# Attention takes centred tokens, with their inverse deviation applied later

## The chip, the cores and the metric

The kernel runs on all 8 cores of one Trainium2 chip. The cores come in pairs: each pair takes one of the four sequences, and each core of a pair owns 512 of its 1024 tokens (every second group of 32). There is no exchange between cores. The metric is the device time of the slowest core, in microseconds. TensorE, VectorE (DVE), ScalarE (ACT) and GpSimd (POOL) run their own instruction streams and meet through semaphores.

## The reference

```python
x = x + 0.5 * ffn(layernorm(x))
x = x + attention(layernorm(x))        # 16 heads of 64, causal, with distance slopes
x = x + 0.5 * ffn(layernorm(x))

# attention(x), which normalises its input once more:
xn = (x - mean) * rsqrt(var + 1e-5) * gamma
q, k, v = heads of xn @ w_q, xn @ w_kv
k, v = two null keys, two null values of each head, put ahead of k, v
q = q / max(|q|, 1e-12) * q_scale      # k likewise
sim = 8 * q @ k^T - slope * |distance|, masked
out = softmax(sim) @ v @ w_out

# ffn(x): groups of 32 tokens; each of 32 x 4 experts takes the token with the
# largest logit of a group, relu(token @ W1 + b1) @ W2 + b2 goes back to that token
```

All is computed in float32; some matmuls split an operand into a high and a low part and add three products.

## The kernel before

The program is a chain of three blocks with barriers between: the first feed-forward part on 8 tiles of 128 tokens, the attention, and the second feed-forward part on the core's own 4 tiles. The change lies in the attention block, `attention()`.

*Its prologue.* VectorE aggregates the token statistics, and `rsqrt` makes the inverse deviation `rstd` in eight steps that each wait for the one before. VectorE and ScalarE then write the normalised tokens `zn`, 4 tiles each; TensorE turns them (the turning of the tokens, into two PSUM banks), ScalarE writes the high part `xh`, VectorE the low part `xl`. TensorE also multiplies the null keys into the query weights, and runs `keep_clock` fillers, which are products of the identity that nobody reads, ahead of and behind the turnings. A float32 product is two matmul records in the trace.

*Its loop.* The 16 heads are 8 pairs. `QOt.p` and `QXu.p` are projections: they make the queries and keys of pair p and the values of pair p-1, for own tiles (QO) and for two foreign tiles (QX). I call QO0.p to QX1.p the projections of step p. ScalarE copies their values into `v` and their queries and keys into `vectors` (steps QOc, QXc). The squares of `vectors` (`SQ`: on VectorE for pair 0, on GpSimd from pair 1 on) are reduced by VectorE (`RS`), limited from below (`RM`, the limiter), and turned into inverse norms: for pair 0 by VectorE's `rsqrt`, later by GpSimd (`NW`). The normalising products (`NM`) give `unit`, in groups 0 (queries), 1 and 2 (keys). `Cg.p` turns a group on TensorE, `Ch` and `Cl` write high and low parts, `Stc.p` are the scores of query tile t, `SM` adds the distances and takes the maximum, `EX` is the exponential, `T` and `Tc` turn the probabilities and copy them, `PV` multiplies them with the values, `Y` with the output weights. `NV` is the product of the null keys' weights with the tokens and, before, the product of the null values (`nvb`, placed in block-diagonal form) with the output weights.

*What sets the order.* Four texts, `PE_ORDER`, `ACT_ORDER`, `DVE_ORDER` and `POOL_ORDER`, list the steps of each engine one after the other; an engine runs its list in this order and waits at a step until its operands are there. `BANKS` maps each step that writes PSUM to one of 7 banks. Where two steps share a bank, the second waits until the copies of the first have freed it: bank 2 is shared by QO2 and C1, bank 4 by QX1 and C2, bank 3 by QX0 and the second bank of S10, the first scores product.

## Time and profile before

| | us |
|---|---|
| median of 3 runs | 256.23 |
| lowest, highest | 254.92, 258.61 |
| the profiled execution's own time | 256.81 |
| its span (slowest core, core 7) | 255.0 |
| span of the other cores | 250.3 to 253.7 |

The profile is of core 7. Its times run from the first instruction; what lies around the span, 1.8 us, is start and end of the program. Over the span TensorE is busy for 93%, VectorE for 74%, ScalarE for 63%, GpSimd for 38%; the attention block is about 48 to 225 us of it. A row of a timeline gives the start, the time from the first to the end of the last of the merged instructions, the engine, the line, the operation, out<-in, the count, and in brackets the idle time ahead of it with what ended it.

### The profile page before, as it was taken

Reading aid. Unit: us, or ns where it says so; the run is one execution under the profiler, and the core shown is the slowest. Engines: PE = TensorE matmul, PEld = TensorE weight load, DVE = VectorE, ACT = ScalarE, POOL = GpSimd, SP = SyncE. Lnnn points to the kernel's source line nnn. Section 1 sums busy time; section 2 is a strip of 40 time slices with the busy share of each in tenths; the row PEclk is TensorE's granted clock in tenths of the full one; section 3 lists DMA queues with packets and bytes.
Section 4 is the critical chain, followed back from the end, with each engine's and each line's share of the span. In section 5 each row is a group of like instructions: output and inputs, shape, how many; then the busy total and the mean of one; then the engine's idle time right before and its main releaser. Section 6 shows DMA issues by size and latency. Waiting matters only on the chain. (4 is left out here: it accounts for less than half of the span.)

```text
span 255.0 us, 7503 instructions; the slowest of 8 cores (250.3 to 255.0 us)
## 1 busy us (share of the span) xinstructions
PE 236.6 (93%) x2845; PEld 210.6 (83%) x2845; DVE 189.4 (74%) x523; ACT 160.1 (63%) x423; POOL 98.1 (38%) x261
## 2 busy tenths in 40 slices
PE   6988969899798999999999999999999999977995
PEld 6956868789786988989988988988979889765893
DVE  4466545857869789988969799788989798365443
ACT  2424853286567959948949948948948768314321
POOL 8701756100839466564147237549046001000000
PEclk9999979979989999999999999999999999999999
DMA  6998440000000000000000000000000000000001
GB/s 148 295 326 293 101 155 0 4 0 3 0 0 1 3 1 3 1 3 1 3 3 0 3 3 3 4 0 3 0 3 3 1 3 0 3 0 4 4 3 44
DMA packets 3220, 9.06 MB, mean 36 GB/s; under 512 B 496, under 2 KB 2416, under 8 KB 2800
## 3 DMA queue, kind: packets, MB, share of 16 engines
q1 hardware_dynamic: 3184, 8.58, 11.1%
q8 instruction: 23, 0.38, 0.6%
q14 instruction: 13, 0.11, 0.1%
HBM read 8.31 MB, written 0.26 MB: 34 GB/s over the span
## 5 line engine op out<-in xcount | busy, mean ns | idle before, releaser
L990 ACT ACTIVATE a_prob<-a_prob,a_neg_max 128x1024 f32<-128x1024 f32 (+3 forms) x64 | 53.3, 837 | 23.4 <-DVE a_neg_max L1118 23.4
L1118 DVE CUSTOM_DVE_ANT_0 a_prob<-a_ring,dist,a_null_min 128x512 f32<-128x512 f32 (+1 forms) x64 | 44.7, 740 | 8.1 <-PE a_ring L847 7.6
L855 PE MATMUL a_ring<-ident,a_prob 128*128 128x128 f32 x320 | 42.8, 275 | 0.0
L873 PE MATMUL a_outT<-a_probT,a_v 128*64 128x128 f32 x640 | 38.9, 275 | 0.0
L873 PEld LDWEIGHTS a_outT<-a_probT,a_v 128*64 128x64 f32 x640 | 34.6, 137 | 4.2 <-issue 3.2
L855 PEld LDWEIGHTS a_ring<-ident,a_prob 128*128 128x128 f32 x320 | 35.5, 140 | 2.9 <-issue 1.7
L762 POOL TENSOR_TENSOR a_square<-a_vectors 128x512 f32<-128x512 f32 x21 | 21.6, 1040 | 24.7 <-ACT a_vectors L1011 17.1
L983 ACT COPY a_probT<-a_ring 128x512 f32<-128x512 f32 (+1 forms) x56 | 27.7, 554 | 4.1 <-PE a_ring L855 3.9
L82 PE MATMUL f_ps<-ident 128*128 128x128 f32 x150 | 22.8, 306 | 4.1 <-POOL ident L1333 2.2
L82 PEld LDWEIGHTS f_ps<-ident 128*128 128x128 f32 x150 | 20.7, 216 | 5.7 <-POOL ident L1333 2.2
L904 PE MATMUL a_ring<-wh,a_xh 128*128 128x256 f32 (+2 forms) x72 | 24.5, 341 | 0.0
L1104 DVE COPY a_probT<-a_ring 128x512 f32<-128x512 f32 (+1 forms) x40 | 22.1, 575 | 2.9 <-PE a_ring L855 2.6
L738 POOL TENSOR_TENSOR a_unit<-a_vectors,a_rnorm 128x512 f32<-128x512 f32 x22 | 22.5, 1043 | 1.7 <-POOLq L68 1.1
L906 PE MATMUL a_ring<-wh,a_xl 128*128 128x256 f32 (+2 forms) x72 | 22.0, 306 | 0.0
L905 PE MATMUL a_ring<-wl,a_xh 128*128 128x256 f32 (+2 forms) x72 | 22.0, 306 | 0.0
L1118 DVE CUSTOM_DVE_ANT_0 a_prob<-a_ring,dist,a_half_min 128x512 f32<-128x512 f32 (+1 forms) x32 | 20.8, 672 | 1.3 <-PE a_ring L847 0.9
L843 PE MATMUL a_ring<-a_kh,a_qh 64*128 64x512 f32 (+1 forms) x96 | 19.9, 409 | 0.7 <-DVE a_neg_max L1118 0.5
L261 PE MATMUL f_ps<-hb,w 128*128 128x128 f32 x128 | 17.4, 295 | 3.0 <-issue 2.5
L261 PEld LDWEIGHTS f_ps<-hb,w 128*128 128x128 f32 x128 | 16.1, 206 | 3.6 <-issue 2.5
L847 PE MATMUL a_ring<-a_kh,a_ql 64*128 64x512 f32 (+1 forms) x96 | 17.3, 352 | 0.0
L845 PE MATMUL a_ring<-a_kl,a_qh 64*128 64x512 f32 (+1 forms) x96 | 17.3, 352 | 0.0
L339 DVE TENSOR_TENSOR f_R<-f_ps,b 128x256 f32<-128x256 f32 (+1 forms) x15 | 8.2, 550 | 11.5 <-PE f_ps L261 11.4
(183 smaller groups left out, 467.3 us busy)
## 6 DMA issues: line engine op xcount, KB each, us to landing
w<-in_W SPq DMA_DIRECT2D x2, 2048.0 KB, 12.4
w_all<-in_w_qkv SPq DMA_DIRECT2D x1, 1728.0 KB, 20.8
x<-in_x SPq DMA_DIRECT2D x2, 256.0 KB, 3.3
...
```

What stands on the lines that cost most here:

```text
L82: nc.tensor.matmul(out, ident[:, :], ident[:, :], start=True, stop=True)
L261: ins = nc.tensor.matmul(r_bank(j)[:, P * k:P * k + P], w2[:, e, :], h, start=True, stop=True)
L738: ops.tensor_tensor(unit[:, g, :, :, :], vectors[pair % 2][:, g, :, :, :], rnorm[:, g, :, :].unsqueeze(3).to_broadcast([P, 4, 2, DH]), ALU ...
L855: ins = nc.tensor.transpose(bank[:, P * (j % 4):P * (j % 4) + P], prob[t][:, h, P * j:P * j + P], ident[:, :])
L873: ins = nc.tensor.matmul(outT[own[h], P * t:P * t + P], v[pair % 3][:, j, own[h]], probT[t][:, h, P * j:P * j + P], start=(j == 0), stop=( ...
L904: nc.tensor.matmul(out, xh[:, c], high, start=True, stop=False)
L905: nc.tensor.matmul(out, xh[:, c], low, start=False, stop=False)
L906: ins = nc.tensor.matmul(out, xl[:, c], high, start=False, stop=True)
L983: nc.scalar.copy(probT[t][:, h, c:e], bank[:, 0:e - c]).then_inc(freed[k], 1)
L990: nc.scalar.activation(p, p, ACT.Exp, bias=neg_max[a][:, t, h:h + 1], scale=-1.0, accum_out=row_sum[a][:, t, h:h + 1]).then_inc(exp_done[t ...
L1104: nc.vector.tensor_copy(probT[t][:, h, c:e], bank[:, 0:e - c]).then_inc(freed[k], 1)
L1118: nc.vector.tensor_tensor_reduce(out=prob[t][:, h, first:end], in0=bank[:, 0:end - first], in1=dist[:, N - wide(t) + first:N - wide(t) + e ...
```

## The change

- The eight steps of `rstd` leave the prologue's start. The tokens `zn` are centred only (VectorE takes tiles 0 to 3 and 7, ScalarE 4 to 6), and the eight steps run on VectorE behind the low parts `xl`, ahead of the loop's list.
- Since the tokens keep their scale, queries and keys are normalised as before, but the limiter's constant 1e-24 becomes a tensor `limit`, 1e-24 times the variance, which GpSimd makes in three products. The limiter takes the maximum of two tensors.
- The values are multiplied with `rstd` as they are copied from PSUM: each plain copy of an own tile becomes a scaled one, and the one copy of a QX step becomes two.
- The null values are placed by two copies (one for each head of the pairs) instead of 16, into `probT` instead of `prob`. Their product with the output weights leaves `NV` and stands behind the turnings of the tokens, in the place of six filler products.
- All four order texts are written anew; `BANKS` stays. Semaphores are renamed and merged.

```diff
@@ PE_ORDER
-    QO0.0 QO2.0 QO1.0 QO3.0 QX0.0 QX1.0 QO0.1 QX0.1 QO2.1 QO3.1 QO1.1 QX1.1 NV.0 QO2.2 QX1.2 C0.0 QX0.2 C1.0 C2.0
...
+    QO2.0 QO3.0 QX1.0 QO1.0 QO0.0 QX0.0 QO3.1 QO1.1 QO0.1 QX0.1 QX1.1 QO2.1 NV.0 QO1.2 QX1.2 QO2.2 QO3.2 QO0.2 C0.0
+    C1.0 C2.0 QX0.2 S10.0 S30.0 S31.0 QX0.3 S20.0 S00.0 T301.0 QO1.3 S21.0 QX1.3 QO0.3 QO2.3 T311.0 T000.0 QO3.3
...
+        limit = sb("limit", [P, 3, 4, 2])
...
         zn = prob[SLOTS - 1][:, 0, :].rearrange("p (t d) -> p t d", t=NK)
-        nvb = prob[SLOTS - 1][:, 1, :].rearrange("p (m s c) -> p m s c", m=HP, s=4)
+        nvb_flat = probT[SLOTS - 1][:, :, :].rearrange("p h c -> p (h c)")
+        nvb = nvb_flat[:, 0:HP * P].rearrange("p (m s c) -> p m s c", m=HP, s=4)
+        nvb_diagonal = nvb_flat[:, 0:HP * (P + 4)].rearrange("p (m r) -> p m r", m=HP)[:, :, 0:P].rearrange("p m (s w) -> p m s w", s=4)
         ring = [ctx.enter_context(nc.psum_tensor(f"a_ring{k}", [P, 4 * P], F32)) for k in range(RING)]
...
         def _(pool):
-            nc.gpsimd.memset(null_keys[:, :, :], 0.0).then_inc(null_keys_zeroed, 1)
-            nc.gpsimd.memset(nvb, 0.0).then_inc(nvb_zeroed, 1)
+            nc.gpsimd.memset(null_keys[:, :, :], 0.0).then_inc(nulls_zeroed, 1)
+            nc.gpsimd.memset(nvb, 0.0).then_inc(nulls_zeroed, 1)
+            pool.wait_ge(var_ready, 1)
+            nc.gpsimd.tensor_scalar(limit[:, 0, :, :], var[:, 0:SLOTS].unsqueeze(2).to_broadcast([P, SLOTS, 2]), 1e-24, None, ALU.mult).then_inc(limit_ready, 1)
+            in_keys = limit[:, 1:3, :, :].rearrange("p g (s o) h -> p (g s) o h", o=2)
+            for o in range(2):
+                ins = nc.gpsimd.tensor_scalar(in_keys[:, :, o, :], var[:, SLOTS * o:SLOTS * o + SLOTS].unsqueeze(2).to_broadcast([P, SLOTS, 2]), 1e-24, None, ALU.mult)
+            ins.then_inc(limit_ready, 1)
             for s, pair in pool_order:
...
             def null_part():
-                pe.wait_ge(nvb_ready, 1)
-                for m in range(HP):
-                    ins = nc.tensor.matmul(outT[:, 3 * P:4 * P], nvb[:, m, :, :], wo[:, m, :], start=(m == 0), stop=(m == HP - 1))
                 width = 2 * NULL * HP
...
             for q in range(NK // 4):
-                pe.wait_ge(zn_ready[q], 1)
+                pe.wait_ge(zn_ready[q], 1 + q)
                 for t in range(4):
...
                 ins.then_inc(zT_full, 1)
-            keep_clock(nc, ident, ring[spare][:, 0:P], 6)
+            pe.wait_ge(nvb_ready, 1)
+            for m in range(HP):
+                nc.tensor.matmul(outT[:, 3 * P:4 * P], nvb[:, m, :, :], wo[:, m, :], start=(m == 0), stop=(m == HP - 1))
             last_values = [s for s, pair in pe_order if s[0] == "PV" and pair == HP - 1][-1]
...
                     if pair:
-                        ins = nc.scalar.copy(v[(pair - 1) % 3][:, 2 * t, :], bank[:, 0:P])
+                        act.wait_ge(rstd_ready, 1)
+                        ins = nc.scalar.activation(v[(pair - 1) % 3][:, 2 * t, :], bank[:, 0:P], ACT.Copy, scale=rstd[:, t:t + 1])
                     if pair < HP:
...
                     if pair:
-                        ins = nc.scalar.copy(v[(pair - 1) % 3][:, 4 * u + 1:4 * u + 4:2, :], by_tile[:, :, 0, :])
+                        act.wait_ge(rstd_ready, 1)
+                        for i in range(2):
+                            t = 2 * u + i
+                            ins = nc.scalar.activation(v[(pair - 1) % 3][:, 2 * t + 1, :], by_tile[:, i, 0, :], ACT.Copy, scale=rstd[:, SLOTS + t:SLOTS + t + 1])
                     if pair < HP:
...
             act.wait_ge(null_full, 1)
-            act.wait_ge(null_keys_zeroed, 1)
+            act.wait_ge(nulls_zeroed, 1)
             keys = outT[:, 0:ROWS].rearrange("p (h c) -> p h c", c=4)[:, :, 0:4:2].rearrange("p (m h) c -> p m h c", h=2)
...
             ins.then_inc(null_keys_ready, 1)
+            act.wait_ge(nulls_zeroed, 2)
+            values = outT[:, 2 * P:2 * P + ROWS].rearrange("p (m h c) -> p m h c", h=2, c=4)[:, :, :, 1:4:2]
+            for h in range(2):
+                ins = nc.scalar.copy(nvb_diagonal[DH * h:DH * h + DH, :, :, 2 * h:2 * h + 2], values[DH * h:DH * h + DH, :, h, :].unsqueeze(2).to_broadcast([DH, HP, 4, 2]))
+            ins.then_inc(nvb_ready, 1)
             act.wait_ge(nm_ready, 1)
-            for t in range(NK // 2, NK):
+            for t in range(NK // 2, NK - 1):
                 ins = nc.scalar.activation(zn[:, t, :], x[:, t, :], ACT.Identity, bias=nm[:, t - NK // 2:t - NK // 2 + 1])
-            ins.then_inc(zn_centred, 1)
-            act.wait_ge(nvb_zeroed, 1)
-            values = outT[:, 2 * P:2 * P + ROWS].rearrange("p (h c) -> p h c", c=4)[:, :, 1:4:2]
-            def place_values(m):
-                for h in range(2):
-                    ins = nc.scalar.copy(nvb[DH * h:DH * h + DH, m, :, 4 * m + 2 * h:4 * m + 2 * h + 2], values[DH * h:DH * h + DH, 2 * m + h, :].unsqueeze(1).to_broadcast([DH, 4, 2]))
-                return ins
-            for m in range(HP // 2):
-                place_values(m)
-            act.wait_ge(zn_centred, 1)
-            act.wait_ge(rstd_ready, 1)
-            for t in range(NK // 2, NK):
-                ins = nc.scalar.activation(zn[:, t, :], zn[:, t, :], ACT.Copy, scale=rstd[:, t:t + 1])
             ins.then_inc(zn_ready[1], 1)
...
                 nc.scalar.activation(in_key_order(xh, q), by_slot(ring[turning[q]]), ACT.Copy, scale=gcol[:, 0:1]).then_inc(high_made, 1)
-            for m in range(HP // 2, HP):
-                ins = place_values(m)
-            ins.then_inc(nvb_ready, 1)
             def scale_last_head(act):
...
                     dve.wait_ge(reduced, pair + 1)
-                    nc.vector.tensor_scalar(norm2[pair % 2][:, :, :, :], norm2[pair % 2][:, :, :, :], 1e-24, None, ALU.max).then_inc(limited, 1)
+                    dve.wait_ge(limit_ready, 2)
+                    nc.vector.tensor_tensor(norm2[pair % 2][:, :, :, :], norm2[pair % 2][:, :, :, :], limit[:, :, :, :], ALU.max).then_inc(limited, 1)
                     if pair == 0:
...
                     nc.vector.bn_stats(bn_next[:, t, :], x[:, t, :])
-            aggregate(nc, dve, step, NK, bn, mv)
-            nc.vector.tensor_scalar(var[:, :], mv[:, :, 1], 1.0 + EPS, EPS * EPS, ALU.mult, ALU.add).then_inc(step, 1)
+            for t in [*range(NK // 2, NK), *range(NK // 2)]:
+                ins = nc.vector.bn_aggr(mv[:, t, :], bn[:, t, :])
+                if t == NK - 1:
+                    ins.then_inc(means, 1)
+            ins.then_inc(means, 1)
+            dve.wait_ge(means, 1)
             nc.vector.tensor_scalar(nm[:, :], mv[:, NK // 2:NK, 0], -1.0, None, ALU.mult).then_inc(nm_ready, 1)
-            dve.wait_ge(step, 1).then_inc(step, -1)
-            rsqrt(nc, dve, step, rstd[:, :], var[:, :], tmp[:, :], tmp2[:, :])
-            dve.sem_inc(rstd_ready, 1)
+            dve.wait_ge(means, 2)
             for t in range(NK // 2):
-                ins = nc.vector.tensor_scalar(zn[:, t, :], x[:, t, :], mv[:, t, 0:1], rstd[:, t:t + 1], ALU.subtract, ALU.mult)
+                ins = nc.vector.tensor_scalar(zn[:, t, :], x[:, t, :], mv[:, t, 0:1], None, ALU.subtract)
             ins.then_inc(zn_ready[0], 1)
+            ins = nc.vector.tensor_scalar(zn[:, NK - 1, :], x[:, NK - 1, :], mv[:, NK - 1, 0:1], None, ALU.subtract).then_inc(zn_ready[1], 1)
+            nc.vector.tensor_scalar(var[:, :], mv[:, :, 1], 1.0 + EPS, EPS * EPS, ALU.mult, ALU.add).then_inc(var_ready, 1)
             dve.wait_ge(null_wh_ready, 1)
...
                 nc.vector.scalar_tensor_tensor(in_key_order(xl, q), by_slot(ring[turning[q]]), gcol[:, 0:1], in_key_order(xh, q).bitcast(F32), ALU.mult, ALU.subtract).then_inc(tokens_ready, 1)
+            dve.wait_ge(var_ready, 1)
+            rsqrt(nc, dve, step, rstd[:, :], var[:, :], tmp[:, :], tmp2[:, :])
+            dve.sem_inc(rstd_ready, 1)
             for s, pair in dve_order:
...
```

How the change moves instructions is shown for three places; `[waits ...]` names the semaphores that a row waits for, and a tile's number stands behind its name. First TensorE, from the null weights to the first projection, before:

```order
L950 MATMUL a_ring3<-a_null_keys,wqT 128x4 [waits a_null_keys_ready]
L950 MATMUL a_ring3<-a_null_keys,wqT 128x4 x7
L82 MATMUL a_ring0<-ident 128x128 x6
L956 MATMUL a_ring5<-ident,a_prob3 128x128 [waits a_zn_ready0]
L956 MATMUL a_ring5<-ident,a_prob3 128x128 x3
L956 MATMUL a_ring4<-ident,a_prob3 128x128 [waits a_zn_ready1]
L956 MATMUL a_ring4<-ident,a_prob3 128x128 x3
L82 MATMUL a_ring0<-ident 128x128 x6
L904 MATMUL a_ring6<-wh,a_xh 128x256 [waits a_tokens_ready]
```

and now:

```order
L956 MATMUL a_ring3<-a_null_keys,wqT 128x4 [waits a_null_keys_ready]
L956 MATMUL a_ring3<-a_null_keys,wqT 128x4 x7
L82 MATMUL a_ring0<-ident 128x128 x6
L962 MATMUL a_ring5<-ident,a_prob3 128x128 [waits a_zn_ready0]
L962 MATMUL a_ring5<-ident,a_prob3 128x128 x3
L962 MATMUL a_ring4<-ident,a_prob3 128x128 [waits a_zn_ready1]
L962 MATMUL a_ring4<-ident,a_prob3 128x128 x3
L966 MATMUL a_outT<-wo,a_probT3 128x128 [waits a_nvb_ready]
L966 MATMUL a_outT<-wo,a_probT3 128x128 x7
```

The second six fillers are gone, and the eight products of the null values stand in their place, with a wait on the null values ahead of them.

VectorE from the low parts of the tokens to the first reduction, before:

```order
L1234 SCALAR_TENSOR_TENSOR a_xl<-a_ring,small,a_xh 128x4x128 [waits a_high_made] x2
L1154 TENSOR_TENSOR a_square<-a_vectors 128x2x128 [waits a_freed6]
L1154 TENSOR_TENSOR a_square<-a_vectors 128x2x128 [waits a_freed2]
L1154 TENSOR_TENSOR a_square<-a_vectors 128x2x128 [waits a_freed1]
L1154 TENSOR_TENSOR a_square<-a_vectors 128x2x128 [waits a_freed0]
L1154 TENSOR_TENSOR a_square<-a_vectors 128x2x128 [waits a_freed3]
L1154 TENSOR_TENSOR a_square<-a_vectors 128x2x128 [waits a_freed4]
L1143 TENSOR_REDUCE a_norm<-a_square 128x8 [waits a_first_squared]
```

and now (`a_tmp`, `a_tmp2` and `a_rstd` are the tiles of the eight steps):

```order
L1238 SCALAR_TENSOR_TENSOR a_xl<-a_ring,small,a_xh 128x4x128 [waits a_high_made] x2
L42 TENSOR_SCALAR a_rstd<-a_var 128x8 [waits a_var_ready]
L43 SCALAR_TENSOR_TENSOR a_tmp<-a_rstd 128x8 [waits a_step]
L44 TENSOR_TENSOR a_tmp<-a_tmp,a_var 128x8 [waits a_step]
L45 SCALAR_TENSOR_TENSOR a_rstd<-a_tmp,a_rstd 128x8 [waits a_step]
L48 SCALAR_TENSOR_TENSOR a_tmp<-a_rstd 128x8 [waits a_step]
L49 TENSOR_TENSOR a_tmp<-a_tmp,a_var 128x8 [waits a_step]
L50 SCALAR_TENSOR_TENSOR a_tmp<-a_tmp 128x8 [waits a_step]
L51 SCALAR_TENSOR_TENSOR a_rstd<-a_tmp,a_rstd 128x8 [waits a_step]
L1153 TENSOR_TENSOR a_square<-a_vectors 128x2x128 [waits a_step,a_freed2]
L1153 TENSOR_TENSOR a_square<-a_vectors 128x2x128 [waits a_freed0]
L1153 TENSOR_TENSOR a_square<-a_vectors 128x2x128 [waits a_freed4]
```

The eight steps stand between the low parts of the tokens and the six squares, three of which are shown.

ScalarE from the vector copy of QO2 of step 2, which waits for the normalising product, to that of QX0, before:

```order
L1011 COPY a_vectors<-a_ring 128x2x128 [waits a_normed2,a_normed0]
L1020 COPY a_v<-a_ring 128x2x128 [waits a_full4]
L1025 COPY a_vectors<-a_ring 128x2x128 [waits a_normed2]
L1032 CAST a_qh<-a_ring 128x512 [waits a_full5]
L1034 ACTIVATE a_kh<-a_ring,key_scale 128x512 [waits a_full2]
L1034 ACTIVATE a_kh<-a_ring,key_scale 128x512 [waits a_full4]
L1020 COPY a_v<-a_ring 128x2x128 [waits a_full3]
L1025 COPY a_vectors<-a_ring 128x2x128 [waits a_normed1]
```

and now:

```order
L1020 COPY a_vectors<-a_ring 128x2x128 [waits a_normed2,a_normed0]
L1032 ACTIVATE a_v<-a_ring,a_rstd 128x128 [waits a_rstd_ready,a_full4]
L1032 ACTIVATE a_v<-a_ring,a_rstd 128x128
L1037 COPY a_vectors<-a_ring 128x2x128 [waits a_normed2]
L1044 CAST a_qh<-a_ring 128x512 [waits a_full5]
L1014 ACTIVATE a_v<-a_ring,a_rstd 128x128 [waits a_rstd_ready,a_full1]
L1020 COPY a_vectors<-a_ring 128x2x128 [waits a_normed1,a_normed0]
L1046 ACTIVATE a_kh<-a_ring,key_scale 128x512 [waits a_full2]
L1046 ACTIVATE a_kh<-a_ring,key_scale 128x512 [waits a_full4]
L1032 ACTIVATE a_v<-a_ring,a_rstd 128x128 [waits a_rstd_ready,a_full3]
L1032 ACTIVATE a_v<-a_ring,a_rstd 128x128
L1037 COPY a_vectors<-a_ring 128x2x128 [waits a_normed1]
```

A projection's copies (QO1 of step 2, bank 1) now stand between the queries' and the keys' copies, each QX has two scaled copies where one plain copy was, and the last copy here, QX0's, is what frees bank 3 for the first scores, which on TensorE now follow QX0 directly.

## Rows read from the trace of the kernel before

**Rows 1.** The cores: us from first to last instruction, mean granted TensorE clock.

```profile
core 5: 250.6 us, clock 1.000
core 7: 255.0 us, clock 0.980
```

**Rows 2.** Stretches, core 7: length, busy PE PEld DVE ACT POOL, PEclk, DMA.

```profile
68.00:72.00 4.00, 2.91 (x14) 2.91 (x15) 4.00 (x5) 1.51 (x4) 1.56 (x3) 0.66 0.00 0
...
80.00:200.00 120.00, 119.98 (x1300) 107.98 (x1302) 105.10 (x280) 94.73 (x250) 62.07 (x154) 1.00 0.01 2
```

**Rows 3.** Timeline of TensorE, core 7, from the null weights to the block's end.

```profile
51.02 1.86 PE L82 MATMUL a_ring<-ident 128*128 128x128 f32 x12
53.39 1.97 PE L956 MATMUL a_ring<-ident,a_prob 128*128 128x128 f32 x8 [0.51 <-DVE a_prob L1227]
55.15 1.72 PE L82 MATMUL a_ring<-ident 128*128 128x128 f32 x12
56.63 0.36 PE L904 MATMUL a_ring<-wh,a_xh 128*128 128x256 f32 x1
...
63.01 1.95 PE L936 MATMUL a_outT<-wo,a_prob 128*128 128x128 f32 x16
...
69.09 1.00 PE L915 MATMUL a_ring<-ident,a_unit 128*128 128x128 f32 x4 [1.55 <-DVE a_unit L738]
...
74.45 0.50 PE L843 MATMUL a_ring<-a_kh,a_qh 64*128 64x512 f32 x2
...
222.52 1.83 PE L82 MATMUL a_outT<-ident 128*128 128x128 f32 x14
```

**Rows 4.** Timeline of VectorE, core 7, from the eight steps to the reductions.

```profile
49.61 0.17 DVE L42 TENSOR_SCALAR a_rstd<-a_var 128x8 int32<-128x8 int32 x1
...
52.22 1.12 DVE L1227 TENSOR_SCALAR a_prob<-x,a_mv,a_rstd 128x128 f32<-128x128 f32 x4 [0.24 <-DVEq L39]
...
55.27 1.60 DVE L1234 SCALAR_TENSOR_TENSOR a_xl<-a_ring,small,a_xh 128x512 fp32r<-128x512 f32 x2 [1.33 <-ACT a_xh L1067]
57.77 1.43 DVE L1154 TENSOR_TENSOR a_square<-a_vectors 128x256 f32<-128x256 f32 x4 [0.90 <-ACT a_vectors L1011]
...
60.48 1.87 DVE L1143 TENSOR_REDUCE a_norm<-a_square 128x8 f32<-128x512 f32 x3
```

**Rows 5.** Timelines of VectorE and GpSimd, core 7, around the inverse norms.

```profile
62.39 0.18 DVE L1166 TENSOR_SCALAR a_norm<-a_norm 128x24 f32<-128x24 f32 x1
...
63.94 0.88 DVE L48 SCALAR_TENSOR_TENSOR a_tmp<-a_rnorm 128x24 f32<-128x24 f32 x1
...
67.46 2.20 DVE L738 TENSOR_TENSOR a_unit<-a_vectors,a_rnorm 128x512 f32<-128x512 f32 x2 [0.24 <-DVEq L39]
...
63.74 3.11 POOL L762 TENSOR_TENSOR a_square<-a_vectors 128x512 f32<-128x512 f32 x3 [14.30 <-ACT a_vectors L1011]
```

**Rows 6.** Timeline of ScalarE, core 7, copies out of PSUM.

```profile
60.19 0.27 ACT L1005 COPY a_v<-a_ring 128x128 f32<-128x128 f32 x1 [0.20 <-PE a_ring L906]
60.36 0.38 ACT L1011 COPY a_vectors<-a_ring 128x256 f32<-128x256 f32 x1
...
63.34 0.42 ACT L1020 COPY a_v<-a_ring 128x256 f32<-128x256 f32 x1
63.60 0.43 ACT L1025 COPY a_vectors<-a_ring 128x256 f32<-128x256 f32 x1
...
66.40 1.15 ACT L1090 ACTIVATE a_nvo<-a_outT,blk 128x128 f32<-128x128 f32 x4
67.41 0.29 ACT L1005 COPY a_v<-a_ring 128x128 f32<-128x128 f32 x1
...
72.26 1.41 ACT L1034 ACTIVATE a_kh<-a_ring,key_scale 128x512 fp32r<-128x512 f32 x2 [1.55 <-PE a_ring L915]
```

**Rows 7.** Timeline of TensorE, core 5, from C0 to the first scores.

```profile
66.34 0.66 PE L915 MATMUL a_ring<-ident,a_unit 128*128 128x128 f32 x4 [1.55 <-DVE a_unit L738]
...
70.14 0.50 PE L843 MATMUL a_ring<-a_kh,a_qh 64*128 64x512 f32 x2
```

More of the change, by code:

```diff
@@ L501 @@
+    T311.5 C2.6 T211.5 T200.5 T201.5 T100.5 PV3.5 S30.6 S31.6 T010.5 T110.5 PV2.5 S10.6 S20.6 S00.6 PV1.5 PV0.5 S21.6
+    T301.6 T300.6 T311.6 T000.6 T310.6 Y.5 T210.6 C0.7 T010.6 C2.7 T100.6 C1.7 PV3.6 T211.6 T110.6 T201.6 T200.6 S30.7
+    S10.7 S31.7 PV2.6 S20.7 S00.7 PV0.6 PV1.6 T310.7 T300.7 T311.7 S21.7 Y.6 T301.7 T000.7 T010.7 T100.7 T210.7 PV3.7
+    T201.7 T110.7 T200.7 T211.7 PV0.7 PV1.7 PV2.7 Y.7
 """
 ACT_ORDER = """
-    QOc0.0 QOc2.0 QOc1.0 QOc3.0 QXc0.0 QXc1.0 QOc0.1 QOc2.1 QOc1.1 QOc3.1 QXc1.1 QXc0.1 NV.0 QOc2.2 QXc1.2 Ch0.0 Ch1.0
@@ new lines @@
+    EX31.1 O.0 EX00.1 Tc301.1 QOc0.4 EX01.1 EX21.1 Tc300.1 QOc2.4 EX10.1 QOc1.4 EX11.1 Ch2.2 Ch0.2 Ch1.2 EX20.1
+    Tc211.1 Tc100.1 Tc110.1 NE.1 Tc210.1 Tc201.1 EX31.2 O.1 EX30.2 EX00.2 QXc0.4 QOc3.4 EX10.2 QXc1.4 QOc1.5 EX11.2
+    EX21.2 Tc301.2 QOc3.5 EX01.2 QOc0.5 QOc2.5 Ch0.3 QXc1.5 Tc100.2 Ch1.3 QXc0.5 EX20.2 Tc300.2 Tc110.2 Ch2.3 NE.2
+    Tc211.2 Tc201.2 Tc210.2 EX30.3 EX31.3 O.2 EX11.3 Tc301.3 EX01.3 EX00.3 EX10.3 QXc1.6 EX21.3 QOc3.6 QOc2.6 EX20.3
+    Ch0.4 QOc1.6 QOc0.6 Ch1.4 QXc0.6 Ch2.4 Tc300.3 Tc100.3 Tc110.3 Tc211.3 Tc201.3 Tc210.3 NE.3 EX30.4 EX31.4 EX11.4
@@ new lines @@
+    O.3 EX00.4 Tc301.4 EX10.4 EX20.4 EX21.4 EX01.4 QOc1.7 QOc2.7 Tc300.4 QOc3.7 Ch0.5 Ch1.5 QXc1.7 QOc0.7 Tc211.4
+    Tc110.4 Tc201.4 NE.4 Tc100.4 Ch2.5 Tc210.4 QXc0.7 EX31.5 O.4 EX30.5 EX10.5 QOc2.8 QXc0.8 Tc301.5 EX01.5 EX00.5
+    EX21.5 QXc1.8 QOc0.8 QOc3.8 EX20.5 QOc1.8 Ch1.6 Tc300.5 Ch0.6 Ch2.6 EX11.5 Tc100.5 Tc210.5 Tc211.5 Tc201.5 NE.5
+    Tc110.5 EX31.6 EX30.6 O.5 EX00.6 Tc301.6 EX21.6 EX01.6 Tc300.6 EX10.6 EX20.6 EX11.6 Ch0.7 Ch1.7 Ch2.7 Tc100.6
+    Tc210.6 Tc110.6 Tc211.6 Tc201.6 NE.6 EX30.7 EX31.7 O.6 EX00.7 Tc300.7 EX01.7 EX10.7 EX21.7 Tc301.7 EX11.7 EX20.7
@@ new lines @@
+    SM010.0 SM211.0 SM201.0 Tc000.0 Tc311.0 Tc310.0 RS.2 Cl0.1 Cl1.1 Tc010.0 Cl2.1 RM.2 ND.1 Tc200.0 SM300.1 SM310.1
+    SM301.1 TR.0 SM311.1 SM100.1 SM200.1 SM110.1 SM000.1 SM010.1 SM210.1 SM201.1 SM211.1 Yd0.0 Tc311.1 Tc000.1 Yd1.0
+    ND.2 Tc310.1 RS.3 Tc010.1 RM.3 Cl0.2 Cl1.2 Cl2.2 Tc200.1 SM310.2 SM300.2 SM311.2 SM301.2 SM110.2 SM100.2 SM000.2
+    SM210.2 TR.1 SM200.2 SM010.2 SM211.2 SM201.2 Yd0.1 Tc000.2 Yd1.1 RS.4 RM.4 Tc010.2 Cl0.3 ND.3 Tc310.2 Cl1.3
+    Tc311.2 Cl2.3 Tc200.2 SM300.3 SM310.3 SM301.3 SM311.3 TR.2 SM110.3 SM100.3 SM000.3 SM010.3 SM210.3 SM200.3 SM211.3
@@ L539 @@
+    NM2.6 NM0.6 NM1.6 NU.6 SQ2.7 NP.4 SQ0.7 NA.5 SQ1.7 NW.7 TS.5 NM0.7 NM1.7 NP.5 NM2.7 NA.6 NU.7 TS.6 NP.6 NA.7 TS.7
     NP.7
@@ L633, in attention @@
         zn_ready = [sem(f"zn_ready{q}") for q in range(2)]
-        zn_centred = sem("zn_centred")
+        means = sem("means")
+        var_ready = sem("var_ready")
+        limit_ready = sem("limit_ready")
         nm_ready = sem("nm_ready")
@@ L970, in _ @@
                     pe.wait_ge(freed[k], fill_count[k])
-                    nc.tensor.matmul(ring[k][:, :], nullT[:, :], nvo[:, :, :], start=True, stop=True).then_inc(null_out, 1)
+                    nc.tensor.matmul(ring[k][:, :], nullT[:, :], nvo[:, :, :], start=True, stop=True).then_inc(null_last, 1)
             keep_clock(nc, ident, outT[:, 0:P], 7)
```

78 lines of the change are left out of this document (28 added, 50 removed).

## The prediction

> **What bounds the kernel now.** I read the cores first. The slowest core spans 255.0 us, core 5 250.6; the profiled execution took 256.81 us, so 1.8 us lie around the span, and it stands 0.58 us above the median of 256.23 [rows 1]. The reader is to see that the core with the granted clock below 1 is the slower one. Then the stretches: from 80 to 200 us TensorE is busy for 119.98 of 120 us, while ScalarE is idle for 25.3 us of it [rows 2]. There every matmul stands in one line, and what another engine saves or loses costs nothing as long as the operands come in time. So I cut the time in two: everything up to the first scores product of head pair 0 (74.45), and the 148.07 us from there to the 14 filler matmul records that close the block at 222.52 [rows 3]. Both order lists put the same TensorE work ahead of the first scores product: the projections of steps 0, 1 and 2, the null products, and the three turnings C of pair 0. So the second piece stays at 148.07 us if nothing makes TensorE wait, and the forecast is a forecast of when 74.45 moves. For this I followed the timelines of TensorE, VectorE and ScalarE over 48 to 75 us.
>
> **The front.** Before, the eight steps of the inverse deviation run from 49.61 to 52.22, 2.61 us [rows 4], and the turnings of the tokens wait for what follows. But TensorE waited only 0.51 us for them: until 52.88 (51.02 + 1.86) it did the 12 filler records behind the null weights, which the change keeps [rows 3]. Without the eight steps the four centrings (1.12 us, [rows 4]) can start where the steps did and end at about 50.7, 2 us before TensorE is free. So of 2.61 us the turnings gain 0.5.
>
> Behind the turnings stood 12 filler records; from their start (55.15) to the first projection (56.63) went 1.48 us, 0.12 each [rows 3]. Now the 16 records of the null values' product stand there: 4 more, 0.5 us. The first projection comes at 56.63 - 0.5 + 0.5 = 56.6: unmoved. The 16 records leave their old place at 63.01 [rows 3], where TensorE soon has a hole of 1.55 us ahead of 69.09 anyway; that only widens the hole.
>
> **Where the eight steps go.** They now stand on VectorE behind the low halves of the tokens and ahead of the first squares. The low halves end at 55.27 + 1.60 = 56.87 [rows 4], now 0.5 earlier, 56.4; plus 2.61 is 59.0. Before, the first square ran at 57.77, and six squares, paced by ScalarE's copies, ended when the reductions began, 60.48. Now the copies are there first and the six run in a row, at 1.43 / 4 = 0.36 us: 59.0 + 2.15 = 61.1, so the reductions begin 0.6 us later. The bounds: 0, where a slow clock on TensorE delays the copies by as much, and 1.2 (59.0 against 57.77), if all the lateness is passed on. I take 0.6, which is the sum itself.
>
> **The inverse norms.** Between the limiter at 62.39 and the normalising product at 67.46 lie 5.07 us, of which three steps take about 0.9 us, as the one at 63.94, instead of 0.18: each ends as one of GpSimd's three squares of pair 1 ends, 3.11 us from 63.74 [rows 5]. GpSimd may start these only when the reductions are over, which now comes at 60.48 + 1.87 + 0.6 = 62.95, and the copies it needs are there by then; so limiter and squares start together. If the limiter slips in first, three steps fall under the squares (63.1 to 66.2) and five, at (63.94 - 62.39) / 5 = 0.31 us, follow: with the 0.24 us ahead of the product it starts at about 68.1, 0.65 late. If the limiter is held too, six follow, and it is 1.0 late. The limiter now reads two tiles instead of one and a constant; in the old trace it never ran beside a square, so both ends stay. I take 0.65, because the limiter follows the reductions on its own engine. The Trainium skill (SBUF — State Buffer, § SBUF: two separate sides) says that a VectorE operation with two SBUF inputs and a GpSimd operation exclude each other for a whole instruction; by that the new limiter waits out a square if the square is first, and the sum below would be 0.35 us higher. The trace agrees in the step of 0.88 us.
>
> The turning C of pair 0 group 0, at 69.09 before [rows 3], is then at 69.75.
>
> **From there to the first scores.** Before, this took 5.36 us: TensorE, at half clock after its hole (0.66 over 68 to 72, [rows 2]), still had four projections of step 2 to do. Now three of them stand ahead of C, in the hole. What ends last is ScalarE, because the first scores fill the bank of the last projection, whose copy stands behind both key copies. ScalarE's chain from C's release: a vector copy 0.26 (63.60 less 63.34), two scaled value copies and their vectors, the queries' copy 0.70, as each of the two key copies of its size (1.41 for both), one more scaled copy and its vectors, the two key copies, and two scaled copies and vectors. A scaled copy costs 0.25 us from start to start (66.40 to 67.41 for four) where a plain one of this size costs 0.17 (60.19 to 60.36) [rows 6]. The sum: 0.26 + 0.76 + 0.70 + 0.51 + 1.41 + 0.76 = 4.4 us. The first scores start at 69.75 + 4.4 = 74.15, 0.3 us earlier. On core 5, whose clock never falls, the old way took 3.80 us (66.34 to 70.14, [rows 7]); there the first scores come 0.65 + 4.4 - 3.8 = 1.25 later, but that core has 4.4 us in hand against the slowest [rows 1].
>
> **Inside the loop.** Each pair's value copies cost ScalarE more: four copies by 0.25 - 0.17 = 0.08 and two, now split in two, by 0.50 - 0.26 = 0.24 (63.34 to 63.60 before): 0.8 us a pair, 6.4 us in eight. It is covered by the 25.3 us of idle time, 3.9 us in each 18.5 us of a pair [rows 2]. The new limiter is one small VectorE operation for another, 0.18 to 0.88 [rows 5]. The three products for the limits on GpSimd have no row before; whatever they take, from 0 to three times a square's 1.04, lies in its 14.3 us of idle time ahead of 63.74 [rows 5]. The two wide copies of null values, 0.17 to 0.59 each by the plain copies next to them in size [rows 6], stand ahead of ScalarE's centrings, whose tokens the turnings need only after 52.9. These three covers hide 6.4, up to 3.1 and up to 1.2 us. Of the added waits, TensorE's on the null values holds up all projections, but these copies end well before the turnings; ScalarE's on the inverse deviation holds up its vector copies and with them GpSimd's squares, but the deviation is there at 59.0 and the first value copy was due at 60.19 [rows 6]; VectorE's on the limits comes some 10 us after they are made. All three cost 0.
>
> **The sum**: 256.81 - 0.3 + 0 = 256.5 us, with 255.4 to 258.5 for this case: 1.1 below if late copies cover the eight steps (0.6) and the 0.5 us at the turnings are kept; 1.0 above with the limiter held (0.35) and the reductions late by 1.2 instead of 0.6, and another 1.0 above because the runs shown lie 1.3 below and 2.4 above their median themselves.
>
> **The rivals.** *The removed pieces pay in full.* The eight steps (2.61) and the 16 records (1.95, [rows 3]) leave the path: 256.8 - 4.6 = 252.2. It needs VectorE to be waiting when the eight steps come; the 0.90 us of wait ahead of the first square [rows 4] speaks for a part of it, and the 2.61 us against the rest. Faster by over 2% would need a clock that stays up on the slowest core too.
>
> *ScalarE becomes the one that frees the banks late*, in the loop. Price up to 6.4 us: 256.5 + 6.4 = 262.9, slower. It decides where a scaled copy frees a bank later than TensorE comes back to it; TensorE's idle time of 0.02 us in 120 says that no bank is late now, and 3.9 us a pair says that there is room, but not where.
>
> *The wider hole pulls the clock down further.* TensorE's hole ahead of C, 1.55 us, grows by the 1.95 us of the 16 records and the 0.65 us by which C is late, less the three projections moved in: to something between 1.55 and 4.15. After the old hole core 7 lost 4 us x 0.34 = 1.4 us of work by 72 [rows 2], which in the new order ScalarE's chain would hide; if the low clock now reaches past the first scores, the loss comes on top: 256.5 + 1.4 = 257.9. Against it: the scores of pair 0 wait for VectorE there, and hide a part. The Trainium skill (TensorE: Matmul & The Clock Gate, § What's actually happening) says that being throttled is the default and activity lifts it, which is the direction of this rival; the fall after the hole agrees.
>
> *The inverse deviation is not really off the path*, only moved along it: that is the forecast.
>
> **How the numbers follow.** Forecast 0.66, the clock 0.13, paid in full 0.12, ScalarE late 0.09. Two per cent, 5.1 us, is about what a measurement of this kernel can tell from no change: below 251.1 lies a quarter of the full payment, 0.03; above 261.4 most of ScalarE's case, 0.07; between them 0.90. The range for 8 in 10 goes from 252.9 to 260.0: it holds the forecast, the clock's case, the ScalarE case where it is paid by half, and some of the full payment.
>
> **What would show it.** The first projection within 0.5 us of its old place from the block's start; VectorE with no wait between the low halves and the reductions; the first C after a wider hole and 0.3 to 1.0 us later; ScalarE without idle time from C to the first scores; TensorE without idle time from 80 us on, and 148 us from first scores to the closing fillers. I am wrong if TensorE shows waits on ScalarE's value copies in the loop, if the 148 us change by over 1.5, or if the first scores come 2 us earlier.

## The result, and the profile after

The changed kernel took 261.61 us (median of 4 runs, 260.81 to 261.90), the kernel before beside it 257.10: a ratio of 1.016, 95% interval 1.011 to 1.021. It is slower by 1.6%, where 256.5 us was forecast and 260.0 was the end of the range. The ratios here and below compare executions in which no die ran at a low clock and which lie within 1.5% of their kernel's fastest. The profiled execution took 260.81 us, 4.0 more than that of before.

The cores of the changed kernel (span, mean granted clock) answer to [rows 1]: core 3 is the slowest, and no core is near the 250.6 us that core 5 had.

```profile
core 0: 256.6 us, clock 0.993
...
core 3: 258.9 us, clock 0.972
core 4: 257.1 us, clock 0.987
```

The stretches of core 3, in the columns of [rows 2]: at half clock (1.2 of 2.4 GHz) all through 72 to 76, where core 7 was at 0.92 before, and TensorE no longer fully busy in the loop (119.10 of 120 us).

```profile
68.00:72.00 4.00, 3.00 (x16) 2.58 (x17) 4.00 (x5) 3.02 (x9) 1.47 (x3) 0.76 0.00 0
72.00:76.00 4.00, 2.93 (x15) 2.34 (x15) 1.95 (x5) 2.27 (x8) 1.54 (x7) 0.50 0.00 0
...
80.00:200.00 120.00, 119.10 (x1274) 104.88 (x1273) 102.97 (x274) 97.15 (x257) 62.79 (x154) 1.00 0.01 2
```

TensorE's timeline on core 3 answers to [rows 3]: the token turnings, the null values' product, the first projection, the first turning of pair 0, the first scores, the closing fillers.

```profile
52.84 1.12 PE L962 MATMUL a_ring<-ident,a_prob 128*128 128x128 f32 x8
53.79 1.95 PE L966 MATMUL a_outT<-wo,a_probT 128*128 128x128 f32 x16
55.50 0.36 PE L913 MATMUL a_ring<-wh,a_xh 128*128 128x256 f32 x1
...
69.00 2.37 PE L924 MATMUL a_ring<-ident,a_unit 128*128 128x128 f32 x12 [2.81 <-DVE a_unit L741]
...
73.72 0.80 PE L852 MATMUL a_ring<-a_kh,a_qh 64*128 64x512 f32 x2 [1.07 <-ACT a_vectors L1037]
...
225.58 1.60 PE L82 MATMUL a_outT<-ident 128*128 128x128 f32 x12
```

The reader is to see two things: the hole ahead of 69.00 is 2.81 us where it was 1.55, and from 73.72 to 225.58 go 151.86 us where 148.07 went before. That second piece is what I had called fixed. I cut every core's time at the same places (block start: the first null key's turning):

| us | start to first scores | to the closing fillers | to the end |
|---|---|---|---|
| before, core 5 (clock never low) | 23.41 | 147.99 | 32.5 |
| before, core 7 (slowest) | 25.97 | 148.07 | 32.5 |
| after, core 0 (clock not low in the block) | 24.31 | 150.72 | 32.7 |
| after, core 3 (slowest) | 26.40 | 151.86 | 33.3 |

On the slowest core: 0.43 + 3.79 + 0.8, less 1.16 by which its block began earlier (47.32 against 48.48), make the 3.9 us of the span. On all eight cores the middle piece was 148.0 to 148.1 before; now it is 150.7 and 150.9 on the two whose clock stays up there (0, 1) and 151.9 to 152.0 on the six that fall to half clock at 68 to 77. So it holds **two losses: 2.7 us on all cores, and 1.2 more on six**. The 0.8 at the end is the issue of the last output transfer, 1.18 us on core 3 and 0.39 on core 7. With plain copies and with the old orders (below) it differed from core to core again, 0.39 to 1.18; in the other variants it was 0.39 on nearly all cores. Why stays open.

Where do 2.7 us sit, when the list of TensorE's waits on core 3 from 80 us on shows one wait on ScalarE? (Columns: us in total, times, longest.)

```profile
PE a_ring L864 <- ACT a_vectors L1020: 0.5, 1, 0.5
```

That wait, with the records around it (T is L864, a turning C is L924), and ScalarE's timeline over the same stretch:

```profile
123.31 0.28 PE L915 MATMUL a_ring<-wh,a_xl 128*128 128x256 f32 x1
124.12 0.85 PE L864 MATMUL a_ring<-ident,a_prob 128*128 128x128 f32 x6 [0.53 <-ACT a_vectors L1020]
124.80 0.60 PE L924 MATMUL a_ring<-ident,a_unit 128*128 128x128 f32 x4
```

```profile
122.25 0.45 ACT L1014 ACTIVATE a_v<-a_ring,a_rstd 128x128 f32<-128x128 f32 x1
122.51 0.45 ACT L1020 COPY a_vectors<-a_ring 128x256 f32<-128x256 f32 x1
...
123.26 0.45 ACT L1014 ACTIVATE a_v<-a_ring,a_rstd 128x128 f32<-128x128 f32 x1
123.51 0.46 ACT L1020 COPY a_vectors<-a_ring 128x256 f32<-128x256 f32 x1
123.76 0.48 ACT L1014 ACTIVATE a_v<-a_ring,a_rstd 128x128 f32<-128x128 f32 x1
```

ScalarE runs from copy to copy; the vector copy at 123.51 frees the bank that the T at 124.12 needs, and scaled copies stand ahead of it at 0.26 us from start to start. The bracket shows 0.53 us of idle time, but from start to start 0.81 went by where 0.12 is usual for that record: the loss is 0.69. A matmul's record is 0.28 long while the next starts 0.11 to 0.12 later, so a wait below some 0.16 us leaves no idle time at all. The Trainium skill (Perfetto Trace Analysis, § Summary: the profiler window per engine type) says that TensorE's recorded end is an estimate; the records agree. So TensorE's busy share could not show me the slack, or now the loss. I therefore counted waits from start to start: the time beyond the usual one between two records of these kinds, where ScalarE's was the last semaphore to come. Such a count is an estimate, good to some tenths of a us, as it depends on what is taken as usual.

### The profile page after: what moved, and what is told of

The parts are those of the page before. It is cut to its first block and busy times, and to the rows that moved or that the text cites. A ratio compares the mean times of both kernels' runs of the same rounds, so it can differ in the third digit from the quotient of the medians.

```text
span 258.9 us, 7530 instructions; the slowest of 8 cores (256.6 to 258.9 us)
## 1 busy us (share of the span) xinstructions
PE 237.5 (92%) x2833; PEld 208.5 (81%) x2833; DVE 189.7 (73%) x524; ACT 162.5 (63%) x420; POOL 98.3 (38%) x264
## 5 line engine op out<-in xcount | busy, mean ns | idle before, releaser
L998 ACT ACTIVATE a_prob<-a_prob,a_neg_max 128x512 f32<-128x512 f32 (+3 forms) x64 | 53.4, 839 | 23.0 <-DVE a_neg_max L1117 23.0
L864 PE MATMUL a_ring<-ident,a_prob 128*128 128x128 f32 x320 | 43.0, 276 | 0.5 <-ACT a_vectors L1020 0.5
L864 PEld LDWEIGHTS a_ring<-ident,a_prob 128*128 128x128 f32 x320 | 35.3, 141 | 4.6 <-issue 2.2
L991 ACT COPY a_probT<-a_ring 128x512 f32<-128x512 f32 (+1 forms) x56 | 28.4, 590 | 4.4 <-PE a_ring L864 4.3
L82 PE MATMUL f_ps<-ident 128*128 128x128 f32 x150 | 21.8, 296 | 4.1 <-POOL ident L1340 2.1
L82 PEld LDWEIGHTS f_ps<-ident 128*128 128x128 f32 x150 | 19.7, 207 | 5.7 <-POOL ident L1340 2.1
L852 PE MATMUL a_ring<-a_kh,a_qh 64*128 64x512 f32 (+1 forms) x96 | 20.8, 426 | 1.8 <-ACT a_vectors L1037 1.1
L924 PE MATMUL a_ring<-ident,a_unit 128*128 128x128 f32 x96 | 14.5, 281 | 2.8 <-DVE a_unit L741 2.8
```

What stands on the lines that cost most here:

```text
L82: nc.tensor.matmul(out, ident[:, :], ident[:, :], start=True, stop=True)
L864: ins = nc.tensor.transpose(bank[:, P * (j % 4):P * (j % 4) + P], prob[t][:, h, P * j:P * j + P], ident[:, :])
L991: nc.scalar.copy(probT[t][:, h, c:e], bank[:, 0:e - c]).then_inc(freed[k], 1)
L998: nc.scalar.activation(p, p, ACT.Exp, bias=neg_max[a][:, t, h:h + 1], scale=-1.0, accum_out=row_sum[a][:, t, h:h + 1]).then_inc(exp_done[t ...
```

## The experiments

The pieces below are as in the table, on cores at full clock unless said.

**Which half of the change costs in the loop?** Three kernels: plain value copies; the changed kernel with the old orders; the kernel before with the new orders.

```diff
-act.wait_ge(rstd_ready, 1)
-ins = nc.scalar.activation(v[...][:, 2 * t, :], bank[:, 0:P], ACT.Copy, scale=rstd[:, t:t + 1])
+ins = nc.scalar.copy(v[...][:, 2 * t, :], bank[:, 0:P])
...
-for i in range(2): ins = nc.scalar.activation(v[...][:, 2 * t + 1, :], ..., scale=rstd[...])
+ins = nc.scalar.copy(v[...][:, 4 * u + 1:4 * u + 4:2, :], by_tile[:, :, 0, :])
```

> The changed kernel, but the values are copied from PSUM unscaled and by the old copies (one plain copy for a foreign step instead of two scaled ones), so the values lack their inverse deviation. In the changed kernel 150.7 us (cores whose clock stays up there) lie between the first scores and the closing fillers, before it was 148.05. Theory A, the scaled copies make ScalarE late: that piece falls back to 148.0 to 148.6, and the time by about 2.5 us to some 259. Theory B, the new order of the steps is what costs: it stays at 150.2 to 150.8 and the time within 1 us of 261.6. Half clock after the first turnings (theory C) is not touched: up to that place the cores are as in the changed kernel but for 0.3 us, which two plain copies before the first scores save.

Measured: 148.5 us in the loop on the four cores whose clock was up after the first scores, 149.7 to 149.8 on the four at half clock: theory A, and the 1.2 us of the half clock stay. 259.51 us, ratio 1.007 (1.003 to 1.010) instead of 1.016. Ahead of the loop the plain copies saved 0.57 us instead of the expected 0.3: on core 5 the first scores came 3.68 us behind the first turning, in the changed kernel 4.25.

Old orders, everything else as changed (the four `..._ORDER` texts replaced):

> The changed kernel with the four order lists of the kernel before; scaled copies, limits, null values and the place of the eight steps stay as changed. Theory A: the piece from first scores to closing fillers is 150 us or more, since ScalarE has the same work. Theory B: it is 148.0 to 148.4. Theory C, the wide hole ahead of the first turning is what brings the long stretch of half clock: four projections stand behind the first turning again, the hole is about 4 us where it was 2.8, and cores at half clock after it are as many as in the changed kernel (six of eight) or more. Time by A 261 to 263, by B 257 to 260.

Measured: 151.1 to 151.3 on all eight cores; the two executions in the ratio took 264.0 and 264.7 us, above A's 263, ratio 1.025 (1.015 to 1.035). Theory A again, and the old lists suit the scaled copies worse than the new. The hole ahead of the first turning was 3.7 to 4.7 us, and all eight cores fell to half clock, five inside it and three at its end. On all of them the clock was up again before the first scores, so the 151.1 to 151.3 hold none of it.

The kernel before with the new orders:

> The kernel before with the four order lists of the changed kernel, plain copies and the eight steps ahead of the turnings. Theory A: first scores to closing fillers 148.0 to 148.6, as the copies are the old ones, and the time within 1.5 us of the kernel before. Theory B: 150 to 151 and 2 to 3 us slower. The hole ahead of the first turning is filled with three projections but loses nothing of the null values' product, so it should be about 0.9 us shorter than in the changed kernel (1.5 to 2), and by theory C fewer cores fall to half clock there than six.

Measured: 148.4 to 148.5 on all cores, ratio 0.999 (0.995 to 1.004). The orders by themselves cost 0.4 us in the loop, the scaled copies the other 2.25. On cores at full clock, from the block's start to the closing fillers: 171.4 us before (core 5), 171.7 with the new orders (core 6), 172.2 with all of the change but the scaled copies (core 5), 175.0 with all of it (core 0). So of 3.6 us the scaled copies are 2.8. The hole that I expected at 1.5 to 2 us was gone: TensorE goes from the last projection to the first turning without idle time, and no core fell there. On core 6, the null values' product, the last projection record, and the turning:

```profile
60.78 1.95 PE L936 MATMUL a_outT<-wo,a_prob 128*128 128x128 f32 x16
...
66.55 0.34 PE L906 MATMUL a_ring<-wh,a_xl 128*128 128x384 f32 x1
66.86 0.55 PE L915 MATMUL a_ring<-ident,a_unit 128*128 128x128 f32 x3
```

**Does the hole bring the half clock?** Fillers in it:

```diff
 k, bank = fill_bank(s, pair)
+if pair == 0 and g == 0:
+    keep_clock(nc, ident, bank[:, 0:P], 10)
 pe.wait_ge(normed[g], pair + 1)
```

> The changed kernel with 10 filler products ahead of the first turning, in its bank and ahead of the wait for the normalised vectors: 20 records of 0.12 us in the hole of 2.8 us. Theory C: no core falls to half clock between 66 and 78 us, first scores to closing fillers 150.7 on all cores instead of 151.9 on six, first scores 0.4 us earlier there; time 1.2 to 2.4 us less than 261.6. Rival: the fall comes from the 1.07 us of idle time ahead of the first scores or from the light work there, and the cores still fall; then the time stays within 0.5 us of 261.6.

Measured: no core fell between 66 and 78, and the loop took 150.6 to 150.8 on all eight. Core 7 over 66 to 78 us, first in the changed kernel, then with fillers (PEclk is the third number from the end):

```profile
66.00:78.00 12.00, 9.79 (x54) 7.61 (x54) 9.52 (x19) 7.34 (x21) 5.71 (x18) 0.72 0.00 1
```

```profile
66.00:78.00 12.00, 9.41 (x72) 7.44 (x73) 11.10 (x29) 9.68 (x27) 5.97 (x17) 1.00 0.00 1
```

So the hole brings the fall, and the fall costs 1.2 us in the loop. In the changed kernel the falls began 1.0 to 1.5 us after the first turning, ahead of the wait for the first scores; that wait stands in both kernels (1.07 us on the cores at half clock, 1.6 to 1.7 on the others). Core 1, which did not fall there, had a hole of only 1.74 us, so it was six of the seven cores with 2.8. The time fell less than expected: 260.90 us, ratio 1.011 (1.002 to 1.019). In the profiled execution the slowest core (2) had fallen to half clock earlier, from 53 to 56, and began its block late, at 50.4. The overlapping intervals do not tell the 0.7 us from none.

The null values' product back in its place and the fillers behind the turnings, without fillers in the hole:

> The changed kernel with the product of the null values back in its old place ahead of the null keys' product and the six filler products back behind the turnings; no fillers in the hole. The 16 records (1.95 us) fill most of the hole of 2.8 us ahead of the first turning. Theory C: about 0.5 us of hole is left, and no core or one falls to half clock between 66 and 78 us; first scores to closing fillers 150.7 on the others; the first projection comes 0.36 us sooner after the turnings. Rival: the cores fall there as in the changed kernel, six of eight.

Measured: one core of eight fell, at 71 to 74, and only after its first scores had begun; 150.6 to 150.8 on the others; the first projection 2.17 us behind the turnings instead of 2.58 (core 0); ratio 1.014 (1.007 to 1.020). The hole was 1.4 us on cores at full clock, where I had expected 0.5, against 2.8 in the changed kernel and 1.55 before: it was the moved product that had filled it.

**How does the loop's loss grow with ScalarE's work?** The version with fillers is the base. First own tiles scaled and foreign tiles by the old plain copy:

> The version with 10 fillers, but the values of the foreign tiles are copied as before, by one plain copy (they lack their inverse deviation); the own tiles' copies stay scaled. From start to start a scaled copy takes 0.25 to 0.26 us and a plain one of its size 0.16, one of double size 0.26: so of 0.88 us that a pair costs ScalarE more, 4 x 0.10 = 0.40 stay. Theory A1, the loop pays in proportion to ScalarE's extra time: first scores to closing fillers 148.45 + 2.25 x 0.40 / 0.88 = 149.5. Rival A2, the splitting in two is what frees banks late: it is 148.4 to 148.8. Rival A3, the own tiles' copies alone are late: 150.4 to 150.8.

Measured: 148.97, between A2's 148.8 and A1's 149.5: the loss is not in proportion to the extra time. Then plain copies of all, the foreign ones still in two:

> The version with 10 fillers, with plain copies of all values (they lack their inverse deviation), but the foreign tiles still in two copies: ScalarE's extra time per pair is 2 x (2 x 0.16 - 0.26) = 0.1 us. Theory A1: first scores to closing fillers 148.45 + 2.25 x 0.1 / 0.88 = 148.7. Rival A2 (the second copy, not its length, costs): 149.5 or more.

Measured: 148.54, under A1's 148.7 and far from A2: the splitting itself is cheap. Foreign tiles scaled and own tiles plain:

> The version with 10 fillers; own tiles' values are copied plain (they lack their inverse deviation), foreign tiles' values scaled, in two copies as changed: 0.48 us per pair more on ScalarE than before. From first scores to closing fillers stood 148.45 without the extra time, 148.54 with 0.1 us a pair, 148.97 with 0.40, 150.70 with 0.88. Theory A1, convex in ScalarE's extra time wherever it lies: between 149.0 and 149.5. Rival A4, the foreign copies stand at places where a bank is awaited, and carry the cost by themselves: 150.0 or more.

Measured: 149.47, the upper end of A1, which I had by then put as convex; the foreign copies do not carry the cost by themselves. But 0.48 us of them cost 1.0 in the loop and 0.40 of the own copies 0.5, so their places may still count for a part. Then more work, a small copy ahead of each own one:

```diff
+nc.scalar.activation(again[:, t, :], bank[:, 0:16], ACT.Copy, scale=rstd[:, t:t + 1])
 ins = nc.scalar.activation(v[(pair - 1) % 3][:, 2 * t, :], bank[:, 0:P], ACT.Copy, scale=rstd[:, t:t + 1])
```

> The version with 10 fillers, with one more small scaled copy (16 columns, to a tile that nobody reads) ahead of each own tile's value copy: four a pair of some 0.15 us, 0.6 us. Theory A1: the piece grows from 150.7 by at least the last slope, 0.6 x 1.73 / 0.48 = 2.2, and at most by all of it, 8 x 0.6 = 4.8: 152.9 to 155.5. Rival, the loss is a fixed one of some places: it stays under 151.5.

Measured: 153.6 and 153.7 on the three cores not at half clock there (0.17 us a copy, so 0.67 a pair), inside A1. The other five took 154.6 to 154.7: they fell to half clock at 71 to 75, 0.5 to 0.8 us after the start of their first scores, although the fillers left only 0.03 us of the hole. Ahead of the first scores TensorE had waited 1.85 us for ScalarE. In the five other versions with 10 fillers no core fell there, after waits of 1.3 to 1.7 us. So the wait ahead of the first scores, the rival named above, may bring a fall too, and a filled hole does not always keep the clock up; where the line lies stays open. In the loop the waits grew long enough to show in the list, on core 2:

```profile
PE a_ring L865 <- ACT a_vectors L1024: 1.6, 2, 1.0
PE a_ring L895 <- ACT a_v L1036: 0.2, 1, 0.2
```

All six together, the waits counted from start to start on one core each:

| | ScalarE's extra us a pair | loop, us | TensorE's waits that end with ScalarE, us |
|---|---|---|---|
| kernel before, new orders | 0 | 148.45 | 0.6 |
| plain, split in two | 0.10 | 148.54 | 0.7 |
| own tiles scaled | 0.40 | 148.97 | 0.8 |
| foreign tiles scaled | 0.48 | 149.47 | 1.3 |
| both scaled (as changed) | 0.88 | 150.70 | 2.0 |
| and a small copy more | 1.55 | 153.65 | 4.3 |

The two parts alone cost 0.5 and 1.0, both together 2.25, more than their sum: that is what shows that the loss grows faster than the work. From row to row it does not grow smoothly (0.08 us more between own and foreign tiles cost 0.5). By this count the waits grow with the loss and tell about two thirds of it (1.4 of 2.25, 3.7 of 5.2); what is left over I could not assign to an engine.

**What did the move of the eight steps bring?** They go back ahead of the centrings:

```diff
 dve.wait_ge(means, 2)
+nc.vector.tensor_scalar(var[:, :], mv[:, :, 1], ...).then_inc(var_ready, 1)
+dve.wait_ge(var_ready, 1)
+rsqrt(nc, dve, step, rstd[:, :], var[:, :], tmp[:, :], tmp2[:, :])
+dve.sem_inc(rstd_ready, 1)
 for t in range(NK // 2):
```

> The version with 10 fillers, with the eight steps of the inverse deviation back ahead of the centrings; they are not applied to the tokens. On a core whose clock does not fall, the turnings of the tokens start 3.97 us after the block's start in the changed kernel, 4.92 before; the first turning of pair 0 20.05 after against 19.62 before. Theory M, the eight steps only change places on VectorE's path: the turnings go back to 4.9 and the first turning of pair 0 stays within 0.2 us of 20.05. Rival, the move brought what the turnings gained: the first turning comes 0.9 later, at 21.0. Rival, the move cost: it comes at 19.6. The piece from first scores to closing fillers stays at 150.7.

Measured, on core 4: the turnings 4.59 us after the block's start (M said 4.9), the first turning of pair 0 at 20.00, first scores at 23.94 against 24.31 in the changed kernel. The turnings wait for VectorE again:

```profile
50.37 1.09 PE L964 MATMUL a_ring<-ident,a_prob 128*128 128x128 f32 x8 [0.45 <-DVE a_prob L1235]
```

The 20.00 agrees with theory M, but it does not decide, because the fillers hold it: TensorE goes from their 20 records to the first turning without idle time.

```profile
63.55 2.39 PE L82 MATMUL a_ring<-ident 128*128 128x128 f32 x20
65.78 1.54 PE L926 MATMUL a_ring<-ident,a_unit 128*128 128x128 f32 x12
```

VectorE's normalising product, which the first turning needs, started 18.05 us after the block's start; with the steps moved, as in the version with fillers, it was 18.42 (core 0). ScalarE's copies behind it and the first scores also came 0.37 sooner. So the last rival is right for the most part: the move cost 0.37 us, of the 0.44 by which the first turning is later than before (20.05 against 19.61).

**Fillers on the old kernel.** Two attempts with fillers on the old pieces: the new orders with `keep_clock` of 2 products ahead of the wait for the null keys and 9 instead of 6 ahead of the token turnings, then the kernel before, orders and all, with these and 6 products in the hole.

> The kernel before with the changed kernel's order lists, and more fillers at the block's start: 2 products ahead of the wait for the null keys and 9 instead of 6 ahead of the turnings, both in holes of 0.44 and 0.73 us. In the run without them four of eight cores fell to half clock between 48 and 57 us and lost 1.0 to 2.2 us. If these holes bring the fall, no core or one falls there, and the time is 1 to 2.5 us under the kernel before; if the fall comes from the light work around them (products of 4 columns), three to five cores still fall and the time is within 1 us of it.

Measured: one core of eight fell between 46 and 58; 256.76 us (median of 12), ratio 0.997 (0.992 to 1.001): not told from the kernel before.

> The kernel before, orders and all, with fillers: 2 products ahead of the wait for the null keys, 9 instead of 6 ahead of the turnings, and 6 in the hole of 1.55 us ahead of the first turning of pair 0. By theory C no core falls to half clock between 66 and 78 us, by the run with fillers at the front at most one or two fall between 48 and 57; first scores to closing fillers stay at 148.05, start to first scores 23.4. Then it is 0.4 to 1 per cent under the kernel before, and under the one with new orders and front fillers by 0.3 us. Rival: falls go on elsewhere, and the time is the same as before.

Measured: 256.53 us (median of 12), ratio 0.993 (0.990 to 0.996); no core at half clock from 66 to 78, the loop at 148.0. Three cores fell between 46 and 60, where one or two were expected, so the fillers at the front are not shown to help: with them four of sixteen cores fell there in two runs, without them eight of sixteen (the kernel before, with its own and with the new orders). The gain of 0.7% is not secure either. Three of the twelve executions (258.9 to 260.2 us) are not in the ratio; with them I estimate 0.996, with an interval that reaches 1 (0.992 to 1.001). It is faster than the changed kernel. On core 1 the fillers leave 0.21 us of the hole:

```profile
62.68 1.50 PE L82 MATMUL a_ring<-ident 128*128 128x128 f32 x12
...
64.39 0.66 PE L917 MATMUL a_ring<-ident,a_unit 128*128 128x128 f32 x4 [0.21 <-DVE a_unit L738]
```

## Why the prediction was wrong

**The turnings and the first projection.** Forecast 0.5 sooner and unmoved. On cores at full clock they came 0.94 and 0.58 sooner (3.97 against 4.91 and 6.55 against 7.13 after the block's start, core 4 after, core 5 before): I had read the 0.5 off core 7, whose slow clock had stretched the fillers ahead. The direction held, and it bought nothing later: what came after waited for VectorE.

**The eight steps, the reductions, the limiter.** Forecast: reductions 0.6 later, first turning 0.65. Measured 0.39 and 0.44 (core 4 after, core 5 before), of which the run with the eight steps back in front puts 0.37 down to their move. The six squares ran in a row, and the limiter slipped in ahead of GpSimd's square (0.18 us at 61.18), which answers to [rows 4, 5]; the three steps that a square stretches are now the first three:

```profile
57.14 2.10 DVE L1153 TENSOR_TENSOR a_square<-a_vectors 128x256 f32<-128x256 f32 x6 [0.24 <-DVEq L39]
59.28 1.87 DVE L1142 TENSOR_REDUCE a_norm<-a_square 128x8 f32<-128x512 f32 x3
61.18 0.18 DVE L1166 TENSOR_TENSOR a_norm<-a_norm,a_limit 128x24 f32<-128x24 f32 x1
61.40 0.99 DVE L42 TENSOR_SCALAR a_rnorm<-a_norm 128x24 int32<-128x24 int32 x1
```

The limiter was not held, so the other end of the forecast (1.0 late) did not arise.

**From the turning to the first scores.** Forecast 4.4 us, measured 4.25 on cores 0 and 1 (3.79 before on core 5). ScalarE's chain was sized well, and the scaled copies are 0.57 us of it. So on a core whose clock stays up the first scores came 0.90 later than before, of 1.25 forecast. On the slowest core I forecast 0.3 sooner, and it was 0.43 later. Against a core at full clock, core 7 had lost 2.56 us to two stretches of half clock ahead of its first scores, and core 3 after lost 2.1 (1.64 ahead of the first turning, 0.47 behind it). I had let ScalarE's chain hide all of the second stretch, and had taken one core's clock in one execution for the kernel's.

**Inside the loop: the step that failed.** "It is covered by the 25.3 us of idle time, 3.9 us in each 18.5 us of a pair" put 0 for ScalarE's extra 0.8 us a pair. The size was right (0.88), the cover was not: 2.25 us came through, 0.28 of 0.88 a pair, and 0.4 from the orders. Idle time over a pair says nothing of the moments when a bank is awaited; at those ScalarE works copy after copy, and what its copies take longer goes into TensorE's line. I had named this as a rival at up to 6.4 us and a chance of 0.09. "No bank is late now" was read off 0.02 us of idle time, in a view where a wait of 0.1 us cannot appear. The start-to-start count gives some 0.4 us of waits on ScalarE before on core 5, so the margin was already used in places.

**The wider hole: the second miss.** I had this rival too, at 0.13 and 1.4 us, as another case and not as a part of the forecast. The hole (2.8 us, inside the 1.55 to 4.15 that the working gave) came with half clock on six of eight cores instead of two, and cost 1.2 us. The Trainium skill (TensorE: Matmul & The Clock Gate, § What's actually happening) says that activity lifts the throttle; the trace agrees where fillers give the hole activity, and all eight cores stay up. The two losses are independent: with fillers the 2.7 stays and the 1.2 goes, with plain copies the 1.2 stays and most of the 2.7 goes. So their costs add, 2.7 + 1.2, which is most of what the slowest core lost. I had given each its own chance and none to both.
